# Dummy products on the first rows, lag coefficients in seven sets, and statistics matmuls between mixing blocks

**Profiler page.** The page is one execution under the profiler, slowest core; times in us unless marked ns, Lnnn a source line. Parts: engine busy times, 40 slices in busy tenths (PEclk is TensorE's granted clock), DMA queues, the critical chain, the costliest instruction groups (busy, mean ns, idle before and its releaser), DMA issues.

```text
span 1201.4 us, 16038 instructions; the slowest of 8 cores (1197.1 to 1201.4 us)
## 1 busy us (share of the span) xinstructions
PE 1181.8 (98%) x6388; PEld 990.1 (82%) x6388; DVE 978.4 (81%) x1152; ACT 583.0 (49%) x982; POOL 134.2 (11%) x245
## 2 busy tenths in 40 slices
PE   7999999999999999999999999999999999999998
PEld 6888888777777777777777777777799999999998
DVE  3477755699999999999899999998874786777887
ACT  4133333566565656575657666563120344333455
POOL 2011102001010101010101011010200111111100
PEclk9999999999999999999999999999998999999999
DMA  9889985375757576665756575546949878877524
GB/s 237 231 227 246 235 200 180 92 167 154 205 139 184 137 198 146 189 154 161 168 167 160 156 181 146 152 99 140 287 135 246 262 249 252 263 254 242 194 115 161
DMA packets 44170, 225.57 MB, mean 188 GB/s; under 512 B 6940, under 2 KB 8197, under 8 KB 28054
## 3 DMA queue, kind: packets, MB, share of 16 engines
q0 software_dynamic: 20704, 119.95, 39.7%
q1 hardware_dynamic: 23130, 101.53, 28.7%
q10 hardware_dynamic: 262, 3.07, 0.8%
HBM read 147.10 MB, written 77.41 MB: 187 GB/s over the span
## 4 chain that ended last, share of the span: by engine, by line
PE 87%; DVE 9%; ACT 2%; issue 1%; DMA 1%; ACTq 0%; DVEq 0%
PE banks L770 48%; PE banks L1035 15%; PE banks L970 10%; PE banks L786 8%; DVE v_sum_a L1094 4%; DVE v_sum_b L1094 3%; PE banks L755 1%; PE banks L843 1%; DVE x_turned L1080 1%; PE banks L891 1%; PE banks L862 1%; PE banks L822 1%; DMA v_x<-in_lag_t 1%; ACT x_turned L1426 1%; ACT v_last_tap L1492 0%
## 5 line engine op out<-in xcount | busy, mean ns | idle before, releaser
L770 PE MATMUL banks<-x_moving,x_turned 128*128 128x480 f32 x3072 | 756.8, 402 | 0.0
L770 PEld LDWEIGHTS banks<-x_moving,x_turned 128*128 128x128 f32 x3072 | 582.2, 190 | 156.2 <-issue 66.0
L1094 DVE SCALAR_TENSOR_TENSOR v_sum_b<-v_rows_b,v_dw,v_sum_b 96x1024 f32<-96x1024 f32 (+1 forms) x161 | 271.5, 1710 | 16.3 <-ACT v_sum_b L1488 13.7
L1094 DVE SCALAR_TENSOR_TENSOR v_sum_a<-v_rows_a,v_dw,v_sum_a 96x1024 f32<-96x1024 f32 (+2 forms) x168 | 273.0, 1648 | 11.1 <-ACT v_sum_a L1488 7.8
L1608 ACT ACTIVATE y<-banks,bias_all 128x128 f32<-128x128 f32 x384 | 109.3, 367 | 162.2 <-PE banks L1035 162.2
L1426 ACT ACTIVATE x_moving<-x_turned_raw 128x768 fp32r<-128x768 f32 x110 | 87.7, 836 | 119.1 <-PE banks L770 113.6
L1356 DVE TENSOR_TENSOR bands<-constants,spread 128x264 f32<-128x264 f32 x384 | 140.7, 425 | 0.8 <-PE banks L1035 0.2
L786 PE MATMUL banks<-v_x,w_fold 96*96 96x512 f32 x256 | 131.5, 594 | 2.1 <-ACT v_rows_a L1466 2.1
L1080 DVE TENSOR_TENSOR x_turned<-x_turned_raw,x_turned 128x1152 fp32r<-128x1152 f32 x64 | 86.4, 1350 | 52.8 <-ACT x_turned L1426 52.8
L970 PE MATMUL banks<-out_w,v_in 97*128 97x128 f32 x1016 | 124.4, 282 | 0.6 <-DVE x_even L1313 0.6
L970 PEld LDWEIGHTS banks<-out_w,v_in 97*128 97x128 f32 x1016 | 121.0, 198 | 0.8 <-issue 0.7
(11 more groups left out here) (227 smaller groups left out, 661.5 us busy)
## 6 DMA issues: line engine op xcount, KB each, us to landing
x_turned_raw<-in_x_tiles SPq DMA_DIRECT2D x64, 576.0 KB, 7.3
v_x<-in_x POOLq DMA_DIRECT2D x48, 768.0 KB, 10.9
v_in<-v SPq DMA_DIRECT2D x32, 768.0 KB, 6.0
v<-v_last_tap POOLq DMA_DIRECT2D x31, 768.0 KB, 10.9
x_in<-in_x_blocks SPq DMA_DIRECT2D x24, 768.0 KB, 8.3
out<-y POOLq DMA_DIRECT2D x72, 256.0 KB, 5.3
v<-v_sum_a POOLq DMA_DIRECT2D x16, 768.0 KB, 7.4
v<-v_sum_b POOLq DMA_DIRECT2D x16, 768.0 KB, 7.5
```

Source lines behind the costliest of these rows:

```text
L770: ins = nc.tensor.matmul(bank(k)[:, 0:LAGN], xt[:, slot, start:start + 128], xm[:, first:first + 5, p * C:(p + 1) * C], start=(r == 0 and ...
L1094: return nc.vector.scalar_tensor_tensor(made, rows, v_dw[:, t:t + 1], made, ALU.mult, ALU.add)
```

**Timings so far.**

| | us |
|---|---|
| time, median of 3 runs (lowest) | 1200.45 (1199.89) |
| the profiled execution: time | 1203.2 |
| its span, slowest core (all cores from 1197.1) | 1201.4 |
| TensorE busy | 1181.8 (98%) |
| VectorE busy | 978.4 (81%) |
| ScalarE busy | 583.0 (49%) |
| GpSimd busy | 134.2 (11%) |

**Reference program.**

```python
def layer0(x, qkv_w, qkv_dw_w, proj_w):          # x: (8, 96, 256, 256) f32
    qkv = conv3x3_depthwise(conv1x1(groupnorm(x), qkv_w), qkv_dw_w)
    q, k, v = split(qkv, 3)                      # 6 heads of 16 channels
    q, k = q / norm(q), k / norm(k)              # norms over the 65536 pixels
    attn = softmax(einsum("bhcn,bhdn->bhcd", q, k) * scale)
    return x + conv1x1(einsum("bhcd,bhdn->bhcn", attn, v), proj_w)

def layer1(x, w1, gamma, beta, mean, var, w2, b2, bias):
    n = groupnorm(x)
    h = sigmoid(batchnorm(mean_over_pixels(n) @ w1.T))
    taps = (h @ w2.T + b2).reshape(8, 96, 3, 3)  # a 3x3 filter for each channel
    return x + depthwise3x3(n, taps) + bias
```

**Patch.** Ahead of the first block TensorE now multiplies each of the first four image rows by itself as soon as it is there (6, 6, 3 and 3 matmuls of 480 columns into bank 0, whose content the first block overwrites). The 13 lags are taken in seven sets: the first holds one lag and the others two. Two sets stand behind the third and fourth image row, and five after blocks 3, 7, 11, 15 and 19. VectorE takes the low half of the first inner row ahead of the coefficients. In the mixing stage the matmul `hidden` and ScalarE's gate come one unit earlier, the nine matmuls of the dynamic filter stand one by one between the mixing blocks of the second half of unit 4, and the twelve of `spread` between those of the first half of unit 7.

```diff
--- before.py
+++ after.py
@@ -83,7 +83,10 @@
 STATS_STEP = 3.15
 EARLY = 111
 V_FIRST = 122
-COEFS_FIRST = 9
+WARM = [6, 6, 3, 3]
+COEF_SETS = 7
+SETS_FIRST = 2
+COEF_STEP = 4
 V_STEP = (BLOCKS - 2 - V_FIRST) / (NU * UP)
 LATE = NU - 1
 FUSED = 7
@@ -130,7 +133,13 @@
 
 
 def coefs_after(block):
-    return [COEFS_FIRST + block] if COEFS_FIRST + block < NL else []
+    p = SETS_FIRST + block // COEF_STEP
+    return [p] if block % COEF_STEP == COEF_STEP - 1 and p < COEF_SETS else []
+
+
+def set_lags(p):
+
+    return slice(max(2 * p - 1, 0), 2 * p + 1)
 
 
 def stats_after(block):
@@ -222,11 +231,11 @@
     return first, (q + 1) * CU * U - 2 + 2 * (q == CHUNKS - 1)
 
 
-PE_STATS = {(0, 1): "v_quad", (1, 1): "x1_squares", (2, 1): "means1", (4, 1): "hidden", (5, 1): "dynamic",
-            (6, 1): "turned", (7, 0): "spread"}
-DVE_STATS = {(0, 1): "v_quad", (1, 1): "x1_squares", (2, 1): "scale", (5, 1): "dynamic", (6, 1): "turned",
+PE_STATS = {(0, 1): "v_quad", (1, 1): "x1_squares", (2, 1): "means1", (3, 1): "hidden", (5, 1): "turned"}
+DVE_STATS = {(0, 1): "v_quad", (1, 1): "x1_squares", (2, 1): "scale", (4, 1): "dynamic", (5, 1): "turned",
              (7, 0): "spread", (7, 1): "bands"}
-ACT_STATS = {2: "std1", 4: "gate"}
+ACT_STATS = {2: "std1", 3: "gate"}
+DYNAMIC_IN, SPREAD_IN = (4, 1), (7, 0)
 
 
 TAP_LAGS = [(LAGS.index((dx, dy)), (1 - dy) * 3 + 1 - dx) for dx, dy in ((0, 0), (0, 1), (1, -1), (1, 0), (1, 1))]
@@ -744,18 +749,22 @@
             def act(name):
                 pe.wait_ge(act_did, at(ACT_STEPS, name))
 
-            def lag_coefs(d):
-
-                if d == 0:
+            def lag_coefs(p):
+
+                if p == 0:
                     pe.wait_ge(lag_taps_loaded, 32)
-                if d >= 2:
-                    pe.wait_ge(setup_taken, d - 1)
-                room = bank(coef_bank(d))
+                else:
+                    pe.wait_ge(setup_taken, p)
+                lags_of = set_lags(p)
+                n = lags_of.stop - lags_of.start
+                rooms = [bank(T_BANK), bank(V_BANK)]
                 for half in range(2):
-                    nc.tensor.matmul(room[0:C, half * QK:(half + 1) * QK], taps[:, half * C:(half + 1) * C],
-                                     taps_lag[:, d, 0:QK], start=True, stop=True)
-                nc.tensor.matmul(room[0:C, 2 * QK:2 * QK + C], taps[:, QK:3 * C], taps_lag[:, d, QK:3 * C],
-                                 start=True, stop=True).then_inc(setup_pe, 1)
+                    nc.tensor.matmul(rooms[half][0:C, 0:n * QK], taps[:, half * C:(half + 1) * C],
+                                     taps_lag[:, lags_of, 0:QK], start=True, stop=True)
+                for i in range(n):
+                    ins = nc.tensor.matmul(rooms[i][0:C, 2 * QK:2 * QK + C], taps[:, QK:3 * C],
+                                           taps_lag[:, lags_of.start + i, QK:3 * C], start=True, stop=True)
+                ins.then_inc(setup_pe, 1)
 
             def lag_products(r, p):
 
@@ -787,15 +796,19 @@
                                  start=True, stop=True).then_inc(v_made, 1)
 
             small = bank(V_BANK)
-            for d in range(COEFS_FIRST):
-                lag_coefs(d)
+            for row in range(HALO + 2):
+                pe.wait_ge(xm_written, row + 1)
+                for _ in range(WARM[row]):
+                    nc.tensor.matmul(bank(0)[:, 0:LAGN], xm[:, 0, 0:128], xm[:, 0, 0:LAGN], start=True, stop=True)
+                if row >= HALO:
+                    lag_coefs(row - HALO)
             for blk in range(BLOCKS):
                 lag_products(blk // PHASES, blk % PHASES)
                 for d in coefs_after(blk):
                     lag_coefs(d)
                 if blk == EARLY + 1:
                     pe.wait_ge(ident_loaded, 16)
-                    pe.wait_ge(setup_taken, NL)
+                    pe.wait_ge(setup_taken, COEF_SETS)
                     dve("squares0")
                     step(nc.tensor.matmul(small[0:C, 0:2], const_("avg_sum", C), st0[:, :], start=True, stop=True))
                 if blk == EARLY + 4:
@@ -969,6 +982,10 @@
                                 rows = v_in[u % V_RING][:, j, cols]
                             ins = nc.tensor.matmul(bank(s)[:, j * C:j * C + 128], rows, out_w1[:, :], start=True,
                                                    stop=True)
+                            if (u, h) == DYNAMIC_IN:
+                                dynamic_piece(s % 2 * UB + j)
+                            elif (u, h) == SPREAD_IN:
+                                spread_piece(s % 2 * UB + j)
                     ins.then_inc(mixed, 1)
                     if (u, h) in PE_STATS:
                         stats_part(PE_STATS[u, h])
@@ -999,23 +1016,35 @@
                 elif part == "hidden":
                     dve("pooled")
                     step(nc.tensor.matmul(bank(6)[0:RED, 0:1], w_1T[:, :], gm1[:, 6:7], start=True, stop=True))
-                elif part == "dynamic":
-                    act("gate")
-                    pe.wait_ge(w_2T_loaded, 16)
-                    for t in range(TAPS):
-                        ins = nc.tensor.matmul(bank(4)[0:C, t:t + 1], w_2T[:, t, :], hid[:, :], start=True, stop=True)
-                    step(ins)
                 elif part == "turned":
                     dve("bias_diag")
                     step(nc.tensor.transpose(bank(6)[0:TAPS, 0:C], vec1[:, 0:TAPS], ident_c))
                     step(nc.tensor.matmul(bank(5)[:, 0:C], const_("ones", C), bias_diag[:, :], start=True, stop=True))
-                elif part == "spread":
+
+            def pieces_of(n, b):
+
+                return range(n * b // (2 * UB), n * (b + 1) // (2 * UB))
+
+            def dynamic_piece(b):
+
+                if b == 0:
+                    act("gate")
+                    pe.wait_ge(w_2T_loaded, 16)
+                for t in pieces_of(TAPS, b):
+                    ins = nc.tensor.matmul(bank(4)[0:C, t:t + 1], w_2T[:, t, :], hid[:, :], start=True, stop=True)
+                    if t == TAPS - 1:
+                        step(ins)
+
+            def spread_piece(b):
+
+                if b == 0:
                     dve("bias_row")
                     pe.wait_ge(select_loaded, 16)
-                    for i in range(12):
-                        ins = nc.tensor.matmul(bank(4 + i // 4)[:, i % 4 * C:(i % 4 + 1) * C],
-                                               sel[:, i * 128:(i + 1) * 128], taps_t[:, :], start=True, stop=True)
-                    step(ins)
+                for i in pieces_of(12, b):
+                    ins = nc.tensor.matmul(bank(4 + i // 4)[:, i % 4 * C:(i % 4 + 1) * C],
+                                           sel[:, i * 128:(i + 1) * 128], taps_t[:, :], start=True, stop=True)
+                    if i == 11:
+                        step(ins)
 
             def channel(n):
 
@@ -1147,18 +1176,26 @@
                 pe("sums_turned")
                 step(nc.vector.tensor_copy(rect_t[:, :], bank(V_BANK)[0:25, 400:400 + C]))
 
-            def keep_coefs(d):
-
-                dve.wait_ge(setup_pe, d + 1)
-                half = 0.5 if d == 0 else 1.0
-                room = bank(coef_bank(d))
-                nc.vector.tensor_scalar(coef_first[:, d, :], room[0:C, 0:2 * QK], half, None, ALU.mult)
-                nc.vector.tensor_scalar(coef_v[:, d, :], room[0:C, 2 * QK:2 * QK + C], half, None,
-                                        ALU.mult).then_inc(setup_taken, 1)
-
-            for row in range(HALO, FIRST_ROWS):
-                for d in range(3 * (row - HALO), 3 * (row - HALO) + 3):
-                    keep_coefs(d)
+            def keep_coefs(p):
+
+                dve.wait_ge(setup_pe, p + 1)
+                half = 0.5 if p == 0 else 1.0
+                lags_of = set_lags(p)
+                n = lags_of.stop - lags_of.start
+                rooms = [bank(T_BANK), bank(V_BANK)]
+                for k in range(2):
+                    nc.vector.tensor_scalar(coef_first[:, lags_of, k * QK:(k + 1) * QK],
+                                            rooms[k][0:C, 0:n * QK].rearrange("c (d a) -> c d a", a=QK), half, None,
+                                            ALU.mult)
+                for i in range(n):
+                    ins = nc.vector.tensor_scalar(coef_v[:, lags_of.start + i, :], rooms[i][0:C, 2 * QK:2 * QK + C], half,
+                                                  None, ALU.mult)
+                ins.then_inc(setup_taken, 1)
+
+            low_half(HALO)
+            for p in range(SETS_FIRST):
+                keep_coefs(p)
+            for row in range(HALO + 1, FIRST_ROWS):
                 low_half(row)
             for blk in range(BLOCKS):
                 for d in coefs_after(blk):
@@ -1510,7 +1547,7 @@
                 if blk == 0:
                     eng.wait_ge(setup_zeros, ZEROS)
                 if blk == EARLY + 1:
-                    eng.wait_ge(setup_taken, NL)
```

(3 more changed lines are left out.)

**Outcome.** The edit cost 0.82% of the run time.

The changed kernel takes 1210.68 us (median of five runs, 1207.89 to 1213.35) against 1200.45 us. The ratio is 1.0082, with a 95% interval of 1.0069 to 1.0094, so it is some 10 us slower. A few executions, one of the kernel before among them (1332.33 us), ran with a lower clock on one die; they are left out of every ratio and range here. The profiled execution has a span of 1208.8 us on its slowest core, core 2, and 1198.9 on core 0, its fastest; before, the cores lay between 1197.1 and 1201.4.

What follows compares the result with a forecast made beforehand. The prediction took TensorE to bound the kernel at both places of the change. Its terms, 12.9 us saved at the start + 3.0 in mixing - 6.5 charged for sets = 9.4 saved, gave 1191 us, range 1181 to 1203.

Steps and rivals of the forecast that it cites:

- the mixing stage gives 3.0 us back: Mixing stage: 32 mixing matmuls behind 18 one-column matmuls lose 3.25 us at clock 0.50; the change takes back 3.0.
- later stages follow TensorE and keep this: After the start: the 12.9 us saved by block 10.5 stays saved through all later stages.
- the 12.9 us forecast for the start: Start: 10.5 blocks (13.4 us) and five sets (9.0 us) from 17.0 end at 39.4 instead of 52.3 us.
- a set between blocks: Start: each of five coefficient sets of two lags was estimated at 1.8 us, half the slow time.
- a steady block: Lag products: a later block takes 1.28 us, against 2.77 at the slow rate of the start.
- dummies that bring the engine to full rate: Ahead of the first block: dummy matmuls bring TensorE to full rate, so products can start near 17.0 us.
- The charge for the coefficient sets: Start: sets are small matmuls that may each bring a clock drop; two of five charged, 6.5 us lost.
- The rival: Start: sets keep TensorE slow to block 19, 39 us lost against 16 gained, about 1223 us; over 2% slower had 0.03.
- the forecast priced at 3.25 us: Mixing stage: 32 mixing matmuls take 7.09 us instead of 3.84 behind 18 one-column matmuls, clock at 0.50.

**Why the prediction was wrong.**

It said 1191 us, 9.4 us faster; the kernel took 1210.7, 10.2 us slower. The main cause is the mixing stage, where small matmuls now stand between mixing blocks: with that part of the change alone the kernel took 1213.4 us against 1200.3, a ratio of 1.0111 (1.0089 to 1.0132). With the new front alone it took 1200.4, a ratio of 0.9998 (0.9976 to 1.0020).

**The step that failed most: the mixing stage gives 3.0 us back.** The prediction saw 18 small instructions followed by 32 mixing instructions at a clock of 0.50, in 7.09 us instead of 3.84, and took it that spreading the small ones between blocks avoids this. There was next to nothing to win: only two of the eight cores of that execution had the drop, and of 17 other executions of the kernel before only three had a core that ended above 1198.7 us, as the cores with the drop did. And spreading does the opposite:

- The turns between the two kinds of matmul cost time even at the full clock. A small matmul of 24 rows and one mixing block take 0.67 us in turns and 0.42 in runs; with the 9-row matmuls it is 0.81 against 0.48. A matmul of 96 rows and one column between mixing blocks took only 0.11 us, so the gap goes with the few rows and not with the few columns. With about eight such rounds in each of the two places this would be 2.0 and 2.6 us, if the clock held. The Trainium skill, TensorEngine Tiling (Array Packing), Key Properties, says that changing the tiling mode drains the engine. A drain of that kind would fit these gaps; no run here shows in which mode a matmul of 24 or 9 rows runs.
- The engine then does less in each microsecond, and the granted clock falls to 0.50 (1.2 GHz) within the first stretch of turns, at 903 us on core 2, and again in the second. Over 900 to 940 us core 2 had a mean clock of 0.74 and 0.66 where before it had 0.98 and 0.93. In time at the full rate that is (0.26 + 0.34) x 20 = 12.0 us lost against (0.02 + 0.07) x 20 = 1.8: 10.2 of the 13.6 us by which the stage grew, from 42.2 to 55.8. Why the clock falls while the engine is counted busy is open. The Trainium skill, TensorE: Matmul & The Clock Gate, What's actually happening, describes a clock that is throttled by default and released by activity. The trace agrees with two levels, 0.50 and 1.00, but here the lower one came while the engine was counted busy for 39.4 of the 40 us.

That it is mainly the turns that cost, and not the earlier place of the work, is shown: with the small matmuls one unit earlier but left in two runs the ratio was 1.0018 (1.0007 to 1.0028). Splitting only the nine of the dynamic filter gave 1.0047 (1.0032 to 1.0062), only the twelve of the other group 1.0069 (1.0049 to 1.0088). How the 13 us divide between the gaps and the clock is read from traces alone, on single cores; no run gave the small matmuls more rows.

**The second failed step: "later stages follow TensorE and keep this".** Of the 12.9 us forecast for the start, 10.6 were there on the best core (the first statistics product came at 177.2 instead of 187.8 us on core 0, without a wait). The rest is small terms: a set between blocks cost 2.0 us with what it takes from the blocks beside it, not 1.8 (four blocks and a set take 7.27 us, and four blocks in a steady stretch 5.29), a steady block takes 1.32 us and not 1.28 (93 blocks in 123.0 us; the count of a window includes the matmuls that its edges cut), and the first four blocks took 7.1 us instead of 5.5.

But the product needs sums over the whole image, which arrives by loads that run beside those of the lag products, and all of these loads now have 10 us less. On the slowest core VectorE waited 37.9 us for them instead of 3.1, and TensorE stood 5.3 us; in an execution of the kernel with the new front alone it stood up to 8.4. Behind the waits of 5 us and more the clock was low, behind two of the three of about 2 us it was not. The kernel's time is that of its slowest core, so the core that waits longest takes the gain of the others: with the new front alone they ended between 1190.0 and 1206.0 in the profiled execution, the slowest of nine. Halving only the bytes that the statistics load, with VectorE's work unchanged, took every wait at that block away and gave 1194.9 us against 1200.4, or 0.9958 (0.9943 to 0.9974) of the kernel before. The prediction had looked at no transfer at all, although in the kernel before the share of the DMA engines was 1.03 to 1.04 from 10 to 40 us on the slowest core and 1.00 to 1.02 from 100 to 150 us on every core.

**A third step, "dummies that bring the engine to full rate",** held on six of the eight cores. On the other two TensorE was at half rate into the first four blocks, the products began at 19.7 and 20.0 us and not near 17.0, and the first statistics product came 6.2 and 5.4 us earlier than before, without a wait. These two ended at 1207.2 and 1207.7 us, close to the slowest, 1208.8, so the wait is not all of what the front lost. The cause is open.

**The charge for the coefficient sets** was 6.5 us, two drops out of five. The five sets between the blocks brought none: the clock stood at 1.00 from 24 to 60 us on all cores of the changed kernel and of the two with its front. One drop, behind the two sets ahead of the blocks, stood on 17 of these 24 cores: it made the first four blocks take 6.8 to 8.3 us instead of 5.5, so 1.3 to 2.8 us. Here the size was too high.

**The rival**, that the sets keep TensorE slow up to block 19 and cost 23 us, did not happen; the slow rate lasted into the first four blocks at most. The time did end on the slower side, but by a road that the prediction had counted as a gain.

**What to carry to other kernels.**

Keep matmuls of few rows together: put by turns between large ones they look free in their number of columns, but here each round of one small and one large matmul added 0.25 to 0.33 us at the full clock, and within the first turns TensorE's clock fell, for the work behind them too. Before you count a saving at the front of a kernel, go to the next point where the engine needs something that another queue brings, and ask whether that is ready as much earlier; if the transfers were full already, it may not be. In a kernel that is as slow as its slowest core, a shorter slack costs by the worst core, not by the mean. And before you count on winning back a drop that one profile shows, look whether the other cores and executions have it.

**What the runs showed of the hardware that was not expected.**

- The same instructions in the same order have the clock drop or not, and in steps. The mixing stage with runs of small matmuls took 42.2 or 45.4 us on the cores of the kernel before, and 42.2, 43.8 or 45.4 us with the new front alone; with the split ones it took 51.3, 52.7, 54.4 or 55.8 us. A single row of a low clock in one core's trace, such as the one that the forecast priced at 3.25 us, holds for that core and that execution: on six of the eight cores of the kernel before that drop was not there.
- With the first 40 us at half rate (a block in 2.77 us, where a later one takes 1.32), the rows of the kernel before still show a granted clock of 1.00. Here the durations tell the rate, and the clock column does not.
- With their DMA engines as full, cores moved different amounts with the same program: with the new front alone, between 60 and 100 us, core 0 had 217 GB/s at a share of 1.02 and core 2 had 245 at 1.00, and it was core 0 that waited 8.4 us. From 60 to 150 us the three cores of that execution that waited moved 221, 223 and 233 GB/s, in the order of their waits (8.4, 5.0 and 2.2 us), and the five that did not wait 235 to 247. In the profiled execution of the changed kernel it is the same: 229, 231 and 234 GB/s with waits of 5.3, 2.0 and 1.9 us, and 238 to 248 without. The Trainium skill, HBM Reference, Specifications (TRN2), says that the two cores of a domain share its bandwidth; no run here shows whether that sets these differences.
